# Gated attention block: stack rows interleaved over the partitions, and VectorE's order inside a slot

**Profiler page.** The page is one execution under the profiler, slowest core; times in us unless marked ns, Lnnn a source line. Parts: engine busy times, 40 slices in busy tenths (PEclk is TensorE's granted clock), DMA queues, the critical chain, the costliest instruction groups (busy, mean ns, idle before and its releaser), DMA issues. The chain is left out here.

```text
span 1367.1 us, 27802 instructions
## 1 busy us (share of the span) xinstructions
PE 1203.8 (88%) x8963; PEld 786.5 (58%) x8995; DVE 1212.9 (89%) x3603; ACT 826.5 (60%) x1336; POOL 549.5 (40%) x1357
## 2 busy tenths in 40 slices
PE   5689898989998988998988659998999799968998
PEld 3457666666666666666666434443433334427887
DVE  3799999999999999999998849997999989988886
ACT  2255656666666665656565536665677599983332
POOL 1177777777777777777776610000000000000000
PEclk9699999999999999999999869999999999988999
DMA  2757575757565666666664202223455455546764
GB/s 78 156 121 183 135 174 139 168 139 164 143 161 146 158 151 153 154 151 158 146 161 112 102 8 93 111 97 127 158 183 185 159 191 196 199 165 205 241 225 169
DMA packets 132369, 207.27 MB, mean 152 GB/s; under 512 B 11159, under 2 KB 97050, under 8 KB 126106
## 3 DMA queue, kind: packets, MB, share of 16 engines
q1 hardware_dynamic: 132250, 205.86, 54.4%
HBM read 125.60 MB, written 79.69 MB: 150 GB/s over the span
## 5 line engine op out<-in xcount | busy, mean ns | idle before, releaser
L670 DVE CUSTOM_DVE_ANT_0 psum<-psum,band 128x178 f32<-128x178 f32 x1024 | 316.5, 372 | 38.4 <-PE psum L878 38.1
L552 ACT ACTIVATE probs<-psum 128x356 f32<-128x356 f32 x512 | 210.6, 468 | 162.7 <-PE psum L895 162.2
L486 POOL TENSOR_SCALAR_AFFINE_SELECT probs<-probs 128x154 f32<-128x154 f32 (+1 forms) x512 | 221.4, 443 | 156.5 <-ACT probs L552 150.5
L1088 PE MATMUL psum<-xnT,w_upT 128*128 (+1 forms) x1152 | 261.1, 384 | 19.0 <-DVE maxima L1312 8.8
L1088 PEld LDWEIGHTS psum<-xnT,w_upT 128*128 128x128 f16 x1152 | 109.9, 99 | 170.0 <-issue 32.6
L878 PE MATMUL psum<-k_stack,q_stack 96*128 96x178 bf16 x1024 | 141.3, 245 | 51.3 <-DVE smax L670 47.4
L495 POOL TENSOR_SCALAR_AFFINE_SELECT probs<-probs 128x254 f32<-128x254 f32 (+1 forms) x512 | 180.3, 375 | 0.0
L895 PE MATMUL psum<-q_stack,k_stack 98*128 98x178 bf16 x1024 | 136.2, 242 | 16.8 <-DMA q_stack<-shiftT 10.5
L670 DVE DVE_READ_ACCUMULATOR2_ANT smax<- 128x1 f32 x1024 | 142.9, 140 | 0.0
L1688 PE MATMUL psum<-w_downT,xnT 128*128 128x256 f16 x1152 | 128.3, 275 | 16.0 <-DVE xnT L1638 16.0
L878 PEld LDWEIGHTS psum<-k_stack,q_stack 96*128 96x128 bf16 x1024 | 74.2, 98 | 109.0 <-DVE smax L670 87.2
(11 more groups left out here) (189 smaller groups left out, 2265.3 us busy)
## 6 DMA issues: line engine op xcount, KB each, us to landing
k_parts_scratch<-k_parts SPq DMA_DIRECT2D x32, 384.0 KB, 2.5
q_parts_scratch<-q_parts SPq DMA_DIRECT2D x32, 384.0 KB, 2.6
k_stack<-k_parts_scratch SPq DMA_DIRECT2D x32, 384.0 KB, 5.1
q_stack<-q_parts_scratch SPq DMA_DIRECT2D x32, 384.0 KB, 7.3
gate_scratch<-g_stage SPq DMA_DIRECT2D x16, 768.0 KB, 3.2
g_in<-gate_scratch SPq DMA_DIRECT2D x16, 768.0 KB, 4.6
sig_scratch<-w_gateT SPq DMA_DIRECT2D x32, 384.0 KB, 2.3
sig_again<-sig_scratch SPq DMA_DIRECT2D x32, 384.0 KB, 3.4
```

Of the source, the lines that this page charges most:

```text
L486: nc.gpsimd.affine_select(out=t[:, :, 0:n], in_=t[:, :, 0:n], pattern=[[0, 2], [1, n]], compare_op=ALU.is_ge, fill=0.0, base=WINDOW - off, ...
L552: nc.scalar.activation(ring_tile(probs, b, pair, c)[:].rearrange("p e j -> p (e j)"), scoreT_bank[c][:, 0:2 * SPAN], ACT.Exp, scale=DK ** ...
L670: ins = nc.vector.tensor_tensor_reduce(out=mine, in0=mine, in1=keep["band"][:, t, :], scale=1.0, scalar=-3e38, op0=ALU.add, op1=ALU.max, a ...
L1088: last = nc.tensor.matmul(bank[:], weights[wp][:, c * I + f * P:c * I + (f + 1) * P], x_parts[:, c, bass.ds(j * (2 * TILE) + xp * TILE, TI ...
```

**Old kernel.**

| what | value |
|---|---|
| median of 3 runs | 1368.02 us (1367.55 to 1368.43) |
| the profiled execution's own time | 1368.83 us |
| its span in the profile | 1367.1 us |
| TensorE busy (matmul) | 1203.8 us, 88% |
| VectorE busy | 1212.9 us, 89% |
| ScalarE busy | 826.5 us, 60% |
| GpSimd busy | 549.5 us, 40% |
| mean granted TensorE clock | 0.965 of full |

**Computes.**

```python
q = proj(layernorm(x), Wq, bq); k = proj(ctx, Wk, bk); v = proj(ctx, Wv, bv)
q = q * cos + rotate_half(q) * sin          # and k likewise
scores = einsum('bhqd,bhkd->bhqk', q, k) / sqrt(16)
scores = where(abs(i - j) <= 50, scores, -1e9)
out = einsum('bhqk,bhkd->bhqd', softmax(scores), v)
x = x + tanh(g_xattn) * (out @ Wo.T + bo)
x = x + tanh(g_ffn) * ffn(layernorm(x))     # quantised activations and weights
```

**Modification.** Two things. The three loads of a stack write every second row: the rows of load 0 are 0, 2, ..., 94, of load 1 33, 35, ..., 95, of load 2 1, 3, ..., 31. Both stacks get the same order of rows, so each product keeps its partner. And inside a slot VectorE takes the maxima ahead of the rotation of q (slot 3), the remainder of k (4), the low part of k (5), the low part of q (6) and the statistics of the next batch (7); the remainder of q stays ahead of the maxima of slot 5. To go with it, ScalarE makes both middle parts behind the slot's exponentials and copies V in slot 4 instead of 5, and GpSimd works out the layer norm's scale in slot 0 instead of slot 7 of the batch before.

```diff
+GROUP_ROWS = ((0, 6 * DK), (2 * DK + 1, 6 * DK), (1, 2 * DK))
...
-                row = 0
-                for g in range(3):
-                    rows = (3 - g) * DK
-                    sp.dma_start(stack[row:row + rows, :, :].rearrange("r s t -> r (s t)"), scratch[n + "_rows"](b.buf, g)).then_inc(stack_loaded[n][b.buf], 16)
-                    row += rows
+                for g, (first, end) in enumerate(GROUP_ROWS):
+                    sp.dma_start(stack[first:end:2, :, :].rearrange("r s t -> r (s t)"), scratch[n + "_rows"](b.buf, g))\
+                        .then_inc(stack_loaded[n][b.buf], 16)
...
@@ GpSimd
-                    if slot == 7:
-                        scale_of(Batch(rnd, unit, -1), moments_taken, scale_steps, scale_ready, moments, scale_small, scale)
+                    if slot == 0:
+                        scale_of(Batch(rnd, unit, 0), moments_taken, scale_steps, scale_ready, moments, scale_small, scale)
...
@@ ScalarE
                     if slot == 4:
                         shift_copy(b2, 1)
                         copy_outT(b3, 1)
-                        middle(b0, "k")
                         high(b0, "q")
-                    if slot == 5:
                         if b0.n == 0:
                             act.wait_ge(consts_set, NBUF)
                         if b0.real:
                             copy_out(b0, projected["v"], 1, 1, bank_b[:].rearrange("p (h d) -> p h d", d=DK),
                                      v_heads(b0.buf)[:, :, 0:DK], v_copied, [(weighted, b0.before(NBUF), PAIRS, PAIRS)])
-                        middle(b0, "q")
...
                     exps(Batch(rnd, unit, late), pair)
                     if slot == 0 and b0.real:
                         normalise(b0, x_in, xn, scale, scale_ready, x_normed)
+                    if slot == 4:
+                        middle(b0, "k")
+                    if slot == 5:
+                        middle(b0, "q")
...
@@ VectorE
                     if slot == 3:
                         shift_parts(b2, 1)
+                    if slot == 5:
+                        remainder(b0, "q")
+                    if slot == 7:
+                        shift_parts(b1, 0)
+                    pair, late = pair_at(slot, S_FIRST)
+                    maxima(Batch(rnd, unit, late), pair)
+                    if slot == 3:
                         rope(b0, "q", bank_a)
                     if slot == 4:
                         remainder(b0, "k")
                     if slot == 5:
                         low(b0, "k")
-                        remainder(b0, "q")
                     if slot == 6:
                         low(b0, "q")
-                    if slot == 7:
-                        shift_parts(b1, 0)
-                        if nxt.real:
-                            reached(dve, x_loaded, nxt, 16, 16)
-                            statistics(nxt, x_in, stats, moments, stats_taken, moments_taken)
-                    pair, late = pair_at(slot, S_FIRST)
-                    maxima(Batch(rnd, unit, late), pair)
+                    if slot == 7 and nxt.real:
+                        reached(dve, x_loaded, nxt, 16, 16)
+                        statistics(nxt, x_in, stats, moments, stats_taken, moments_taken)
```

**After the run.** Run time stayed within half a per cent, down by 0.34%.

The changed kernel takes 1364.12 us (median), the kernel before, run beside it, 1367.89 us: ratio 0.9966, 95% interval 0.9953 to 0.9979, 3.8 us faster. The forecast was 1342 us, 26 us faster, in a range of 1318 to 1368 us.

What follows compares the result with a forecast made beforehand. The prediction took VectorE to set the pace of the attention stage. Its terms, 0.7 + 0.5 - 0.2 - 0.2 = 0.8 us a batch, times 32 is 26 us, gave 1368 - 26 = 1342 us, range 1318 to 1368.

Steps and rivals of the forecast that it cites:

- The pace: Attention stage: VectorE, busy 283.0 of 300 us, sets the pace; only its idle time and inflated operations can be won.
- 0.7 us a batch for the low part of q: Start of a batch: 0.68 us of VectorE work falls into its wait for the scores, gaining 0.7 us a batch.
- 0.5 us for the remainder of k: VectorE's remainder of k (1486 ns) no longer runs beside GpSimd's addition of q's rotation, gaining 0.5 us a batch.
- 0.2 us lost where k's and q's remainders follow each other: ScalarE's high part of q and middle part of k get little slack, costing 0.2 us a batch.
- 0.2 us net lost at the loads, which leave later: Stores and stack loads leave about 1.2 us later; interleaved rows may shorten loads; net cost 0.2 us a batch.
- The way to the other side: Shift rows land over 1 us late, maxima of slot 3 wait 1.5 us a batch: about 1375 us; slower 0.15.
- Two readings: Trace figures in the prediction: VectorE works about 21.4 us a batch; feed-forward, from about 760 us on, is untouched.

**Why the prediction was wrong.**

The forecast was 1342 us; measured were 1364.12 us against 1367.89.

**Main cause.** The new order on VectorE is worth nothing on top of the interleaved rows, because a batch isn't held by VectorE's list alone but also by ways that run through ScalarE. With the stack rows interleaved and VectorE's old order kept, the kernel took 1364.14 us: the whole gain, and the new order adds 0.0 us (each time is good to about 2 us). ScalarE, 61% busy over the span, works about 6.3 us without a gap in each batch, from the split of q and k into parts to the copy of the transposed attention output. TensorE's output projection, and behind it the scores that VectorE waits for, cannot start before that copy. Moving only that copy ahead of one slot's exponentials in the changed kernel, with VectorE's program untouched, gave 1353.15 us, 11.0 us less, and shortened a regular batch from 22.37 to 21.90 us.

**The pace.** The prediction's first step was that VectorE sets the pace, read from its 283 busy us of 300. This was the step that failed. The idle 17 us showed that something closed the loop besides VectorE; I took it for one chain over VectorE and TensorE, in which the projection and the next scores are released by the maxima of slot 6, and looked for no second as long. The trace before had it: ScalarE's work ran gapless from k's remainder to the copy, ended at 416.95 us, and the projection's matmuls began at 417.30.

**0.7 us a batch for the low part of q.** It was to fall into VectorE's wait ahead of the maxima of slot 0, and it brought nothing. With interleaved rows and only this moved, the kernel took 1366.09 us against 1364.14 without. VectorE's 0.7 us left the way, and TensorE's projection then waited 0.46 us a batch (12.0 us in 26 waits) for ScalarE's copy; a regular batch took 22.50 us instead of 22.48. In the changed kernel VectorE's stretch ahead of slot 0 grew by about 0.5 us and TensorE's by as much, 0.41 us of it that same wait, so VectorE waited 1.04 us after 1.00.

**0.5 us for the remainder of k.** It was to shrink once GpSimd's addition of q's rotation no longer ran beside it. That was right: it fell by 0.66 us, from 1486 to 830 ns. But little of it was time won. The changed order let q's products, and so GpSimd's sum, come a slot's maxima later (1.2 us), and ScalarE's gapless work began from there. By my reading of the traces the way over q's sum, 22.37 us, replaced the one over k's remainder, 22.48. Those 0.11 us a batch do not show in the kernel's time: in the profiled executions, one of each, the changed kernel's first batch comes out 1.9 us later and its last 2.8 us later than with the rows alone, though the regular batches between them are shorter. Why is open.

**0.2 us lost where k's and q's remainders follow each other.** Fair in size: q's remainder rose by 0.15 us, and VectorE stood idle ahead of it for 0.15 us a batch (3.9 us in 26). Of these 3.9 us the trace puts only 0.5 down to a wait for ScalarE's high part.

**0.2 us net lost at the loads, which leave later.** Here the sign was wrong. Interleaving does not spread a load over more rows, but the same rows over a wider range of partitions. With it there is no cost: TensorE's waits for the shift rows, 11.9 us in 600 at its weight loads, went to 1.1, and the rows alone gave the whole gain. So the forecast's direction came true by luck: the part that was counted as a gain gave nothing, and the part that was counted as a loss gave it all.

**The way to the other side.** Late shift rows and the maxima of slot 3 waiting behind them were put at 1.5 us a batch and 1375 us. This is real when the rows stay contiguous: the new order with contiguous rows took 1413.75 us, with 1.3 us a batch of TensorE waiting for the shift rows. The wait was sized about right; 1.5 us in 32 batches are 48 us, so the 1375 us still counted on gains that did not come. Interleaving is what averts it: the last load of q lands 5.0 us after issue instead of 8.1 in the same order with contiguous rows. By the Trainium skill, SBUF — State Buffer, section "Door 1: The DMA port swizzle", partitions 0 to 63 reach only 8 of 16 DMA ports and 64 to 127 the other 8. By that rule, 48 contiguous rows from row 0 use 8 ports and every second row up to 94 all 16; the trace agrees in direction, 8.4 us before to 5.3 with the rows alone changed.

**Two readings.** 283.0 of 300 us are 21.3 us a batch, not 21.4. And attention does not end at about 760 us: its last batch comes out at 806.9 us in the trace before. The sum rests on neither.

**What stays open.** Which way closes the loop in each order isn't settled to a tenth of a microsecond. Two forecasts made from the loop missed: q's products put back ahead of the maxima of slot 3 in the changed kernel gave 1372.63 us, where 1352 was expected, because V's projection and copy became ScalarE's next wait; and the copy moved early together with the low part of q, in the otherwise old order with interleaved rows, gave 1361.45 us instead of about 1348. Several ways through ScalarE lie within a few tenths of each other, and shortening one shows the next. The change also reordered ScalarE (the middle parts and the copy of V) and GpSimd (the layer norm's scale). These parts were never run apart from VectorE's, so what each of them costs or gives isn't shown.

**What to carry to other kernels.**

In a pipeline over several engines, an engine's idle time can be filled with gain only if the end of that wait stays where it is when the work moves: follow the releaser of that wait back over all engines, not over the busiest one, and look for a stretch where a half-idle engine works without a gap. When several ways round are within a few tenths of a microsecond of the batch's length, a reordering is worth no more than what it takes off each of them. And test a compound change in parts: here the interleaved rows made all the gain, and the new order would have cost 46 us without them (1413.75 against 1367.89 us).

**What the runs showed of the hardware.**

- A VectorE operation with two SBUF inputs stretches while GpSimd adds two SBUF tensors. k's remainder took 1.56 us where GpSimd's addition covered its first 1.0 us, and 0.83 us in the changed kernel, where only the last 0.28 us of that addition lie over it. In the changed kernel with the early copy, one subtraction for the shift rows took 1.28 us (in the changed kernel the median is 0.28 us), as GpSimd's addition of 1.26 us had begun 0.03 us before it. The Trainium skill, SBUF — State Buffer, section "Who interferes with whom", says that a VectorE instruction with two SBUF inputs contends with a GpSimd instruction that reads SBUF, and that the port pair they share is an exclusive lock. Both cases agree within about 0.25 us: an estimate from these durations, of VectorE waiting the overlap out and then working 0.8 or 0.2 to 0.3 us, gives 1.8 and about 1.5 us.
- The same 768 KB of a stack's three loads landed in 5.3 instead of 8.4 us (last load of q, from its issue) only by a stride of two over the destination partitions. A regular batch stayed at 22.48 us; the kernel took 1364.14 us instead of 1367.68.
